# Loading the first three expert weight parts in quarters, paced by the batch-norm convolution

### Which function is being tuned?

```python
h = _tdnn(x)      # 5-tap convolution 128 -> 128, then batch norm over all 8 sequences, then relu
h = h + _mamba(_layernorm(h))    # in_proj, 3-tap conv, silu, softplus, 16-state scan, gate, layernorm, out_proj
x = _layernorm(h)
probs = softmax(x @ router_w + router_b); top_w, top_idx = top_k(probs, 42)       # 42 of 64 experts
comb = scatter(softmax(top_w))
hid = gelu(einsum('td,edh->teh', x, w1) + b1)                                     # w1: 64 x 128 x 256
y = einsum('teh,ehd->ted', hid, w2) + b2                                          # w2: 64 x 256 x 128
h = h + einsum('ted,te->td', y, comb)
```

### What does the change do?

The parts 0, 1 and 2 are each issued as four transfers of 512 columns (256 KB). A transfer is issued when `phase_done` has reached the number in the table: part 0 at 1, 2, 3 and 4 finished phases, part 1 at 5, 5, 6 and 6, part 2 at 7, 7, 8 and 8. Whoever waits for a staging buffer waits for all four transfers of these parts. Parts 3 to 15 are loaded as before.

```diff
+FRONT_PIECES = {0: [1, 2, 3, 4], 1: [5, 5, 6, 6], 2: [7, 7, 8, 8]}
...
         def staged(eng, p):
-            eng.wait_ge(stage_in[p % STAGES], 16 * (p // STAGES + 1))
+            eng.wait_ge(stage_in[p % STAGES], 16 * sum(len(FRONT_PIECES.get(q, [0])) for q in range(p % STAGES, p + 1, STAGES)))
             after(eng, signal["down_done"], PAIRS * (p // 2 - W_RING + 1))
...
             def load(p):
                 grp, layer = divmod(p, 2)
                 if p >= STAGES:
                     lo_ready(sp, p - STAGES)
+                if p in FRONT_PIECES:
+                    width = GROUP_COLS // len(FRONT_PIECES[p])
+                    for i, done in enumerate(FRONT_PIECES[p]):
+                        at = slice(width * i, width * (i + 1))
+                        sp.wait_ge(signal["phase_done"], done)
+                        sp.dma_start(stage[p % STAGES][:, at], (w1, w2)[layer][grp][:, at]).then_inc(stage_in[p % STAGES], 16)
+                    return
                 sp.dma_start(stage[p % STAGES][:], (w1, w2)[layer][grp]).then_inc(stage_in[p % STAGES], 16)
```

### Where does the old version spend its time?

The page is one execution under the profiler, slowest core; times in us unless marked ns, Lnnn a source line. Parts: engine busy times, 40 slices in busy tenths (PEclk is TensorE's granted clock), DMA queues, the critical chain, the costliest instruction groups (busy, mean ns, idle before and its releaser), DMA issues.

```text
span 243.9 us, 3305 instructions; the slowest of 8 cores (238.1 to 243.9 us)
## 1 busy us (share of the span) xinstructions
PE 218.6 (90%) x1099; PEld 120.4 (49%) x1099; DVE 213.2 (87%) x276; ACT 175.1 (72%) x308; POOL 136.1 (56%) x104
## 2 busy tenths in 40 slices
PE   0999979696768799989999889999999999999994
PEld 0455535242333355455555446555655566666662
DVE  4798898899999988898999999996699999895463
ACT  5477796999677504598777668588685797988970
POOL 2410000219899970100899758389396587886970
PEclk9998899979999999999998899888998899999999
DMA  6999129945584506720044310413040000000000
GB/s 153 280 232 357 43 87 271 328 100 168 82 116 104 68 11 194 252 117 0 0 176 172 124 48 3 172 39 133 4 172 0 1 3 0 0 3 0 0 0 31
DMA packets 8481, 24.65 MB, mean 101 GB/s; under 512 B 1138, under 2 KB 5906, under 8 KB 6418
## 3 DMA queue, kind: packets, MB, share of 16 engines
q1 hardware_dynamic: 8466, 24.47, 34.8%
HBM read 24.23 MB, written 0.24 MB: 100 GB/s over the span
## 4 chain that ended last, share of the span: by engine, by line
PE 54%; DVE 17%; DMA 9%; ACT 7%; issue 5%; POOL 5%; DVEq 0%; POOLq 0%
PE ysum L776 7%; PE ysum L772 7%; PE ysum L773 7%; DMA cs<-bc_rows 6%; PE pair L745 6%; PE pair L561 6%; PE pair L746 6%; PE pair L752 6%; POOL hc L506 4%; DVE w_split L335 4%; DVE m L1303 4%; PE ysum L767 2%; PE ysum L561 2%; ACT m L968 2%; DVE w_split L328 2%
## 5 line engine op out<-in xcount | busy, mean ns | idle before, releaser
L540 POOL TENSOR_TENSOR m_lo<-m,m_hi 128x742 f16<-128x742 f32 x47 | 93.2, 2001 | 41.6 <-ACT m_hi L974 28.1
L968 ACT ACTIVATE m<-pair,cols 128x371 f32<-128x371 f32 x126 | 64.5, 571 | 22.0 <-PE pair L752 21.7
L1303 DVE TENSOR_TENSOR m<-m,pair 128x742 f32<-128x742 f32 x60 | 53.2, 919 | 12.4 <-ACT m L968 9.5
L974 ACT CAST m_hi<-m 128x742 f16<-128x742 f32 x57 | 45.5, 811 | 5.8 <-DVE m L1303 5.8
L745 PE MATMUL pair<-x_hi,w_split 128*128 128x371 f16 x126 | 41.8, 334 | 1.1 <-ACT m L968 0.9
L746 PE MATMUL pair<-x_hi,w_split 128*128 128x371 f16 x126 | 41.8, 334 | 0.0
L773 PE MATMUL ysum<-m_hi,w_split 128*128 128x371 f16 x120 | 40.0, 334 | 0.0
L772 PE MATMUL ysum<-m_hi,w_split 128*128 128x371 f16 x120 | 40.0, 335 | 0.0
L335 DVE SCALAR_TENSOR_TENSOR w_split<-stage,w_split 128x2048 f16<-128x2048 f32 (+4 forms) x19 | 36.4, 1929 | 0.1
L776 PE MATMUL ysum<-m_lo,w_split 128*128 128x371 f16 x120 | 30.2, 335 | 2.3 <-POOL m_lo L540 1.2
L752 PE MATMUL pair<-x_lo,w_split 128*128 128x371 f16 x126 | 31.5, 333 | 0.1
(11 more groups left out here) (238 smaller groups left out, 316.6 us busy)
## 6 DMA issues: line engine op xcount, KB each, us to landing
stage<-w_dram SPq DMA_DIRECT2D x16, 1024.0 KB, 6.2
cs<-bc_rows SPq DMA_DIRECT2D x16, 185.5 KB, 4.9
x_all<-x_dram SPq DMA_DIRECT2D x8, 187.5 KB, 5.4
mats<-mats_dram SPq DMA_DIRECT2D x1, 688.0 KB, 8.5
bs<-bc_rows SPq DMA_DIRECT2D x3, 185.5 KB, 7.7
w_split<-w_dram SPq DMA_DIRECT2D x4, 128.0 KB, 6.6
tap_rows<-conv_rows_dram SPq DMA_DIRECT2D x1, 384.0 KB
tw<-tok_w_dram SPq DMA_DIRECT2D x1, 320.0 KB, 3.2
```

Of the source, the lines that this page charges most:

```text
L540: pool.tensor_tensor(m_lo[n % SPLIT_BUFS][:], m[n % BUFS][:], m_hi[n % SPLIT_BUFS][:], ALU.subtract).then_inc(signal["m_lo_made"], 1)
L968: act.activation(m[n % BUFS][:, h, :], up_banks(n)[h][:, 0:T], ACT.Gelu, scale=-1 / (XSCALE * WSCALE), bias=col["b1"][:, k:k + 1]).then_in ...
L974: act.copy(m_hi[n % SPLIT_BUFS][:], m[n % BUFS][:]).then_inc(signal["m_hi_made"], 1)
L1303: dve.tensor_tensor(m[n % BUFS][:], m[n % BUFS][:], halves_of(spread_bank[1 - grp % 2][:, 0:T]), ALU.mult).then_inc(signal["m_made"], 1)
```

### How long did it take before?

| what | us |
|---|---|
| median of 3 timed runs | 242.83 |
| lowest, highest | 242.36, 260.92 |
| span of the profiled execution, slowest core | 243.9 |
| spans of the 8 cores in it | 238.1 to 243.9 |

### What did the forecast say?

TensorE was taken to bound the kernel where the change acts; late parts 1 and 2 add 0 to 0.5 us, most likely 0.2, to 242.83, giving 243.0 us, range 241.5 to 245.0.

### Faster or slower?

The kernel now needs 1.1% more time.

The kernel became slower: the ratio of its time to that of the kernel before is 1.0112, with a 95% interval of 1.0057 to 1.0166. That is 2.7 us of 242.8, where the prediction had 0.2. Of ten executions of each kernel, seven before and four after were disturbed (259 to 265 us against 242 to 246 us, with a lower granted clock on part of the cores); the ratio leaves them out.

A forecast was written before the change was run, and what follows sets the result against it.

The forecast's parts named there:

- the place and the order of events: Front loads: nothing removed from the path; a late part 1 first eats 0.33 us idle before the batch-norm logarithm.
- the matmuls of the convolution set the end: Chain up to 25.6 us: runs through the convolution matmuls without a DMA; no weight part is waited for.
- Part 2, the other one that could come late: There at 28.8 to 30.1 us, wanted at 29.58; if late, delays layer norm's square and root and the last split.
- how long half a part takes to land: Last quarters of parts 1 and 2: half a part estimated to land in 3.2 to 4.5 us.
- The prediction's own strongest rival: Loads: eight cores share memory, half takes as long as whole; some 2 us in both parts, 248 us; over 2% slower: 0.04.
- when the part is wanted: ScalarE's second split: part 1 wanted at about 25.1 us, there at 24.2 to 25.5 us.

### Why was the prediction wrong?

**What the measured loss is.** The change made the kernel 1.1% slower (interval 0.6 to 1.7%), because the second weight part (part 1) landed after ScalarE wanted it. ScalarE stood idle before the split of that part for 1.7 to 4.6 us on the eight cores, 3.2 on average, against 0.5 on average in a profile of the kernel before at the same clock up to there, and the batch-norm logarithm, the relu and all else stand behind that split in ScalarE's order. Two runs show this. With the transfers of before and only 3.87 us of work added to ScalarE at that place, the kernel took 1.95% longer (0.9 to 3.0%). With the same pacing mechanism, but whole parts issued after 1, 3 and 5 phases instead of in quarters up to the eighth, the ratio to the kernel before was 1.0007 (0.9974 to 1.0039).

**Right: the place and the order of events.** The prediction said that nothing would be gained on the path, and that the danger was a late part 1 holding up the batch-norm logarithm. That is the path that the trace after shows. It also said that the matmuls of the convolution set the end up to there and no weight part did. That holds for the slowest core of the profile it was read from, at a granted clock of 0.81; at clock 1.00 the slowest core of the kernel before already waited 1.71 us for part 1, and its chain runs through that transfer. Part 2, the other one that could come late, held ScalarE up on two cores only after the change (1.23 and 0.20 us), because its reader was late itself.

**Wrong: how long half a part takes to land.** The prediction put the last two quarters of part 1 at 3.2 to 4.5 us, from a single transfer of 320 KB that took 3.2 us. That was the first transfer of the program, issued into an empty queue, with the first rows of the sequences issued from 0.4 us behind it. On core 1, the slowest, the two quarters took 6.4 and 8.2 us, and from the issue of the first at 20.05 us to the landing of the second at 28.6 us it was 8.6. With the part issued whole at 19.8 us it took 6.3 us on the same core: the last quarter came later than the whole part. Over the eight cores the last quarter took 5.2 to 8.2 us. This one term, about 4 to 5 us too small on the core that set the end, is the step that failed. The prediction's own strongest rival, that half a part would take as long as a whole one, had this size right; but it reckoned with eight cores sharing the memory and with a delay of both parts, and its 248 us did not come. Whether the sharing is the reason was not tested.

**Wrong: when the part is wanted.** The deadline of 25.1 us was read from an execution in which the granted clock was 0.81 from 16 to 31 us. With the clock at 1.00, as in the trace after, the first split began at 22.1 us and the part was wanted at 24.0, which is 1.1 us earlier; its last quarters were issued less than 1 us earlier, at 20.05 and 20.42 us instead of 21.0. A second profile of the kernel before, at clock 1.00, shows that three cores had no slack at all: ScalarE already waited 0.8, 1.2 and 1.7 us for part 1 there. Even in the first profile core 0 waited 0.76 us for it; the prediction looked at core 1 alone.

**Missing: TensorE's clock behind the gap.** Between the slowest cores the second split began 2.4 us later (28.65 against 26.28 us), but the logarithm of the layer norm's variance 4.3 us later (37.87 against 33.57). Most of the rest is TensorE: it had nothing to do for 5.6 us while the relu was held up, and its granted clock from 32 to 36 us was 0.50 (the lower of its two levels, 1.2 GHz instead of 2.4). The clock fell between 30 and 36 us on seven of the eight cores after the change, and not on the one where TensorE's idle before the centring product was shortest (2.68 us); in the kernel before at full clock it fell on one core only. The products that follow are on the path:

```profile
30.48 0.89 PE L618 MATMUL ysum<-h,center 128*128 128x371 f32 x2 [2.71 <-ACT h L867]
31.21 1.02 PE L350 MATMUL pair<-stage,scaled_ident 128*128 128x512 f32 x2
...
32.64 0.89 PE L621 MATMUL ysum<-sq,ones_ln 128*128 128x371 f32 x2 [0.20 <-ACT sq L879]
```

```profile
32.85 1.60 PE L626 MATMUL ysum<-h,center 128*128 128x371 f32 x2 [5.64 <-ACT h L875]
34.25 1.91 PE L351 MATMUL pair<-stage,scaled_ident 128*128 128x512 f32 x2
...
36.38 1.44 PE L629 MATMUL ysum<-sq,ones_ln 128*128 128x371 f32 x2
```

The first block is TensorE's timeline of the slowest core of the kernel before at clock 1.00, the second that of the slowest core after. The idle in brackets grew from 2.71 to 5.64 us, and the three rows went from 2.80 to 4.95 us, 2.15 us more. Of the idle clock the Trainium skill, "TensorE: Matmul & The Clock Gate", section "What's actually happening", says that an array left idle runs at 1.2 GHz until it has been busy again; the 0.50 behind the idle of 5.64 us agrees.

**Nothing was given back later.** The gate's product behind the scan starts at 90.05 us before (at clock 1.00, slowest core) and at 94.05 after, the first routing reduction at 103.39 and 107.40, and the first multiplication of the experts' loop at 114.60 and 118.62: 4.0 us at each. The profiled execution after was one of the longer ones (245.8 us, the others 244.0 to 246.3) and that of before one of the shorter (241.3 us), so the 4.0 us exceed the 2.7 us of the ratio.

**How the loss divides.** Whole parts issued as late as the last quarters gave 1.0048 (1.0012 to 1.0084) and a mean idle of 2.35 us, on every core. Quarters issued without the waits gave 1.0062 (1.0015 to 1.0109) and 1.1 us, on five cores. The mean start of the batch-norm logarithm over the eight cores orders the runs by the two causes: 26.8 us before, 28.7 with the late whole parts, 28.0 with the quarters alone, 29.3 with both. So either of the two, the late issue and the cutting, costs something by itself; by the idle the late issue is the larger one. How much of the time is due to each can't be read from the ratios, whose intervals overlap.

**What stays open.** Why the quarters move slowly. With waits between them they moved 161 to 245 GB/s from 20 to 24 us over the eight cores (mean 206), where whole parts issued at the same phases moved 265 on average. Without waits they moved 198 on average from 14 to 18 us, where whole parts moved 312, and 350 from 20 to 24 us. The DMA engines counted as busy for 0.69 to 0.93 of the time in the first of these cases and for 0.89 on average in the second. No run separates the rows of 2 KB from the number of issues.

### What carries over to other kernels?

Before a transfer is delayed, compare its landing, measured under the same load, with the time at which its reader wants it; a landing time taken from the first transfer of the program was about 4 us or more too short on the slowest core here. Do not count on pieces landing sooner than the whole when the reader waits for all of them: the quarters alone made the kernel 0.6% slower. Pacing the same parts in time was worth nothing (ratio 1.0007), so there was nothing to gain by it here and something to lose. Read a deadline from executions at full clock and from all cores: at full clock three cores already waited for the part that one core of a slower execution showed to have slack. And look at what stands behind the waiting instruction in its engine's order: here a weight split stood ahead of the batch-norm root, which all else needed, and held it up, and the gap then cost TensorE its full clock.

### What did the runs show of the hardware?

- The granted clock of one and the same kernel was, on the slowest core, 0.81 from 16 to 31 us and 0.89 from 120 to 200 us in one execution, and 1.00 in both stretches in another. The two slowest spans were 243.9 and 238.9 us. A gain or loss read from two traces has to be cleared of this first. The Trainium skill, "TensorE: Matmul & The Clock Gate", section "Seeing it yourself", states a limiter that takes a die to 13/16 of the clock, 0.81, when three of its cores run dense matmuls. The level agrees with the 0.81 of the first execution; that it holds while such a load lasts does not agree with the 1.00 of the second.
- The time of a transfer hardly fell with its size under this load: over the eight cores the paced quarters of 256 KB took 3.1 to 8.2 us to land (median of a core 4.8 to 5.8), whole parts of 1 MB paced late 5.0 to 7.1 (5.3 to 6.7).
- Twelve transfers of 256 KB issued with nothing to wait for kept SyncE busy from 8.4 to 20.2 us on one core, single issues taking up to 2.0 us; those of the paced quarters took 0.33 us in the median.
- With the first three parts issued without waits, a core's transfers moved 312 GB/s on average over the eight cores from 14 to 18 us when the parts went out in transfers of 1 MB, and 198 when in transfers of 256 KB, with the DMA engines counted as busy for 0.96 and 0.89 of the time. A high DMA share is not a high rate.
- From 20 to 24 us the quarters that queued behind each other reached 353 to 375 GB/s on seven of the eight cores, in rows of 2 KB. The Trainium skill, "HBM Reference", section "Specifications (TRN2)", gives about 358 GB/s as the share of a core when both cores of a pair load; six of the seven rates lie within 2% of it, the seventh 5% above.
